# Moving the side jobs, sums and waits of a two-layer attention kernel to other places of its loop

**Trace summary.** How to read it: one execution, slowest core, us unless ns; L and a number is a source line. 1 busy time by engine, 2 the same in 40 slices (tenths; PEclk the granted TensorE clock), 3 DMA queues, 4 the chain that set the end, 5 groups by cost and what they waited for, 6 DMA issues and landing times. The chain is left out here.

```text
span 1277.0 us, 33870 instructions
## 1 busy us (share of the span) xinstructions
PE 1196.3 (94%) x13840; PEld 745.5 (58%) x13840; DVE 877.9 (69%) x1896; ACT 681.3 (53%) x1297; POOL 593.4 (46%) x611
## 2 busy tenths in 40 slices
PE   5889999999999999999976999999999999999997
PEld 4433444444443444443345787887878787787876
DVE  5866787777878777786635657576685757567665
ACT  2455667666666766665752544534454444445453
POOL 2056676676867667685732314223131413223131
PEclk9598999999999999999987999999999999999999
DMA  7634355453535545255031001010101001010100
GB/s 197 137 80 105 83 119 127 95 120 86 113 88 115 136 90 122 70 116 170 10 100 45 4 10 44 3 51 4 51 4 50 3 10 44 3 51 4 34 4 18
DMA packets 57994, 86.74 MB, mean 68 GB/s; under 512 B 8304, under 2 KB 38256, under 8 KB 57840
## 3 DMA queue, kind: packets, MB, share of 16 engines
q1 hardware_dynamic: 57840, 84.58, 27.3%
HBM read 50.40 MB, written 33.55 MB: 66 GB/s over the span
## 5 line engine op out<-in xcount | busy, mean ns | idle before, releaser
L979 DVE TENSOR_REDUCE negmax<-s_bank 128x1 f32<-128x512 f32 x512 | 331.7, 679 | 52.8 <-PE s_bank L670 52.8
L1143 POOL TENSOR_TENSOR room<-room 128x512 f32<-128x512 f32 x248 | 309.4, 1280 | 104.9 <-ACT room L820 104.9
L820 ACT ACTIVATE room<-t_bank 128x512 f32<-128x512 f32 x512 | 290.6, 599 | 87.6 <-PE t_bank L680 85.2
L670 PE MATMUL s_bank<-kst,qst 48*128 48x512 f32 x512 | 210.4, 484 | 21.0 <-DVE negmax L979 16.7
L680 PE MATMUL t_bank<-qst,kst 50*128 50x512 f32 x512 | 212.2, 476 | 9.7 <-ACT room L820 7.4
L680 PEld LDWEIGHTS t_bank<-qst,kst 50*128 50x128 f32 x512 | 84.1, 188 | 117.9 <-ACT room L820 65.2
L1857 POOL TENSOR_TENSOR win<-rt,apart 128x512 f32<-128x512 f32 x32 | 41.9, 1332 | 231.7 <-DVE rt L1687 231.7
L693 PE MATMUL a_bank<-room,v 128*32 128x512 f32 x1024 | 139.0, 615 | 0.0
L670 PEld LDWEIGHTS s_bank<-kst,qst 48*128 48x128 f32 x512 | 83.9, 193 | 48.6 <-DVE negmax L979 43.3
L1844 POOL TENSOR_TENSOR ex<-ex,rc 128x256 f32<-128x256 f32 x64 | 42.0, 655 | 141.8 <-DVE rc L1715 141.8
L1433 PE MATMUL pr<-xt_h,win_h 128*128 128x512 f32 x256 | 106.2, 415 | 0.5 <-issue 0.5
(11 more groups left out here) (247 smaller groups left out, 2266.2 us busy)
## 6 DMA issues: line engine op xcount, KB each, us to landing
park<-qk_h SPq DMA_DIRECT2D x128, 128.0 KB, 2.4
qst<-park SPq DMA_DIRECT2D x64, 192.0 KB, 3.8
kst<-park SPq DMA_DIRECT2D x64, 192.0 KB, 4.3
park<-qk_l SPq DMA_DIRECT2D x64, 128.0 KB, 2.4
room<-in_x SPq DMA_DIRECT2D x8, 512.0 KB, 5.7
xr<-in_x SPq DMA_DIRECT2D x8, 512.0 KB, 6.4
room<-x SPq DMA_DIRECT2D x8, 512.0 KB, 4.1
out<-so SPq DMA_DIRECT2D x32, 128.0 KB, 1.7
```

Source lines behind the costliest of these rows:

```text
L670: pe.matmul(s_bank[S_BANK[w]][:, :], qst[slot][rows, j, c * P:(c + 1) * P], kst[slot][rows, j, :], start=True, stop=True).then_inc(m.s_don ...
L820: act.activation(probs[:, c, j, :], t_bank[w % 2][:, :], ACT.Exp, scale=SCALE0).then_inc(m.exp_done, 1)
L979: dve.tensor_reduce(negmax[:, i_par, 2 * odd + j, c:c + 1], s_bank[S_BANK[w]][:, :], X, ALU.max, negate=True).then_inc(m.max_done, 1)
L1143: add = pool.tensor_tensor(sums[:, pair, h, :], probs[:, 2 * pair, h, :], probs[:, 2 * pair + 1, h, :], ALU.add)
```

**Timings so far.**

| | value |
|---|---|
| median of 3 runs | 1277.49 us (1276.27 to 1278.79) |
| profiled execution, its time / its span | 1278.79 / 1277.0 us |
| PE busy | 1196.3 us, 94% |
| DVE busy | 877.9 us, 69% |
| ACT busy | 681.3 us, 53% |
| POOL busy | 593.4 us, 46% |
| granted TensorE clock, mean | 0.967 |

**Reference program.**

```python
xn = _layernorm(x)
# layer 0 attention: 8 heads, two score maps each, F = 16
scores = einsum('bqhif,bkhif->ibhqk', qs, ks_) * F ** -0.5
atts = softmax(scores)
o = einsum('bhqk,bkhe->bqhe', atts[0] - diff_weight * atts[1], vs)
s = ((o * rsqrt(mean(o * o) + eps) * norm_w) @ Wo.T + bo) * (1.0 - diff_weight)
# layer 0 ffn: logits, top 2 of 8, softmax of the two, rank 16
g = _silu(SCALING * einsum('btr,bte,eor->bto', ce, gate, routed))
x = x + s * g
# layer 1: attention with distance embeddings, 16 heads, and a second gate
x = x + _L1_attn_ref(_layernorm(x), ...) * _silu(_L1_ffn_ref(...))
```

**Patch.** It moves work to other places, in five engine programs, and changes no operation. Side jobs get other slots and a slightly other order (both XT first, the next batch's first projection three places earlier, V before the last projection). Denominator steps go from units 1 and 7 of a quarter to units 3 and 7, the evacuation of the values from unit 8 to 9. Gate, normalisation and square operations move. In odd units `score_exp` is issued ahead of `score_max`, as in even ones. GpSimd adds the parts of the next x earlier and makes two residuals later, and the DMA program interleaves `place_max`, parks, fills and stores in another order.

```diff
-SLOTS = ((0, 1), (0, 3), (0, 5), (0, 7), (0, 9), (0, 13), (0, 15),
+SLOTS = ((0, 1), (0, 3), (0, 5), (0, 9), (0, 11), (0, 13), (0, 15),
          (1, 1), (1, 3), (1, 5), (1, 7), (1, 9), (1, 11), (1, 13), (1, 15),
-         (2, 1), (2, 5), (2, 7), (2, 9), (2, 13),
-         (3, 1), (3, 5), (3, 7), (3, 9), (3, 13), (3, 15))
-JOBS = (("XT", 1, 0), ("V", 0, 2), ("XT", 1, 1), ("M", 1, 1), ("V", 0, 3), ("TD", -1, 0), ("TA", -1, 0),
-        ("TA", -1, 1), ("TA", -1, 2), ("TA", -1, 3), ("M", 2, 0), ("PROJ", 4, 0), ("ZT", -1, 0), ("OT", -1, 0), ("OT", -1, 1),
+         (2, 3), (2, 5), (2, 9), (2, 11), (2, 14),
+         (3, 1), (3, 5), (3, 9), (3, 11), (3, 13), (3, 15))
+JOBS = (("XT", 1, 0), ("XT", 1, 1), ("V", 0, 2), ("M", 1, 1), ("V", 0, 3), ("TD", -1, 0), ("TA", -1, 0),
+        ("TA", -1, 1), ("PROJ", 4, 0), ("TA", -1, 2), ("TA", -1, 3), ("M", 2, 0), ("ZT", -1, 0), ("OT", -1, 0), ("OT", -1, 1),
         ("PROJ", 5, 0), ("WF", -1, 0), ("M", 3, 1), ("WF", -1, 1), ("WF", -1, 2),
-        ("PROJ", 6, 0), ("WF", -1, 3), ("M", 4, 0), ("PROJ", 7, 0), ("V", 1, 0), ("V", 1, 1))
+        ("PROJ", 6, 0), ("WF", -1, 3), ("M", 4, 0), ("V", 1, 0), ("PROJ", 7, 0), ("V", 1, 1))
 assert len(SLOTS) == len(JOBS) and tuple(sorted(SLOTS)) == SLOTS
 
-STATS, NORM_ENDS, NORMS = ((2, 11), (2, 12)), (2, 14), ((3, 10), (3, 11), (3, 12), (3, 14))
-GATE = ((1, 7), (1, 8), (1, 11), (1, 12), (1, 13), (1, 14), (1, 15), (2, 3), (2, 4), (2, 7), (2, 8), (2, 10),
-        (2, 15), (3, 0), (3, 2), (3, 3), (3, 4), (3, 6))
-GATE_EXP = (2, 13)
-SQUARES = ((1, 11), (1, 12), (1, 14), (2, 0))
-SUM_STEPS, EVAC_STEP, DEVAC = (1, 7), 8, (0, 11)
+STATS, NORM_ENDS, NORMS = ((2, 11), (2, 12)), (2, 13), ((3, 10), (3, 12), (3, 14), (3, 15))
+GATE = ((1, 5), (1, 6), (1, 7), (1, 13), (1, 14), (1, 15), (2, 5), (2, 6), (2, 7), (2, 13), (2, 14), (2, 15),
+        (3, 1), (3, 2), (3, 3), (3, 4), (3, 5), (3, 6))
+GATE_EXP = (3, 0)
+SQUARES = ((1, 11), (1, 12), (1, 13), (1, 14))
+SUM_STEPS, EVAC_STEP, DEVAC = (3, 7), 9, (0, 10)
...
+                place_max(i + 1, 1)
                 if b < B - 2:
                     load_x(b + 2)
...
-                place_max(i + 1, 1)
-                place_max(i + 2, 2)
-                if not last:
-                    park_parts(i + 4)
-                    fill_stacks(i + 4, 0)
-                    park_parts(i + 5)
-                    fill_stacks(i + 5, 1)
-                place_max(i + 3, 3)
-                for t in range(2):
-                    if b:
-                        store_x1(b - 1, t)
+                for hf in (1, 2):
+                    if not last:
+                        park_parts(i + 3 + hf)
+                        fill_stacks(i + 3 + hf, hf - 1)
+                    place_max(i + hf + 1, hf + 1)
+                if b:
+                    store_x1(b - 1, 0)
                 if not last:
                     park_parts(i + 6)
                     fill_stacks(i + 6, 2)
                 if b:
+                    store_x1(b - 1, 1)
+                if not last:
+                    place_max(i + 4, 0)
+                if b:
                     store_x1(b - 1, 2)
                 if not last:
-                    place_max(i + 4, 0)
                     park_parts(i + 7)
...
-                        if w % 2 == 0:
-                            score_exp(g, w, hf, HALF * b + hf)
+                        score_exp(g, w, hf, HALF * b + hf)
                         ahead = hf * UNITS + w + LEAD
                         if not (last and ahead >= HALF * UNITS):
                             score_max(g + LEAD, ahead % UNITS, ahead // UNITS % HALF, HALF * b + ahead // UNITS)
-                        if w % 2:
-                            score_exp(g, w, hf, HALF * b + hf)
...
+                if not last:
+                    add_parts(b + 1)
                 if not first:
                     add_maps(b - 1)
                 add_pair(b, 1, 0)
                 if not first:
                     rms_of(b - 1)
                 add_pair(b, 1, 1)
+                add_pair(b, 2, 0)
                 if not first:
                     residual(b - 1, 0)
-                add_pair(b, 2, 0)
-                if not first:
-                    residual(b - 1, 1)
-                if not last:
-                    add_parts(b + 1)
                 add_pair(b, 2, 1)
                 if b < B - 2:
                     rstd_of(b + 2)
                 if not first:
+                    residual(b - 1, 1)
                     residual(b - 1, 2)
```

**Estimate beforehand.** TensorE was taken as the limit of the layer-0 loop, busy 76.98 us of 80, with some 21 us idle to win. The terms gave 1277.5 - 4 - 6 + 4 = 1271.5 us, predicted as 1272, between 1261 and 1287.

**After the run.** Run time went up by 1.3%.

The changed kernel takes 1292.69 us, median of 4 (1291.41 to 1296.13); with it the kernel before took 1276.88 us. The ratio is 1.0129, 95% interval 1.0102 to 1.0155: slower by 1.3%, about 16 us.

The account below looks back on a forecast made before the run.

Parts of the forecast that it names:

- more slack: Layer-0 loop: M and first PROJ jobs get more slack, part of the 6 us gain from fewer waits for maxima.
- one bare slot: Slot (2, 1) without filler, burst at (2, 3): one wait of about 0.5 us per batch, 4 us lost.
- Denominators behind a value step: Layer-0 loop: all eight denominator steps of a batch follow a value step, where four did; gains 4 us.
- Exponential's scores first and gates spread: Odd units and gate places: late maxima no longer hold ScalarE's next tile; a third of the waits saved, 6 us.
- The strongest rival, 1289.5 us: Layer-0 loop: bursts starve ScalarE and VectorE; bare units cost 12 us beside 4, slack gains nothing; slower had chance 0.32.
- the two scores of a unit would still run side by side: Score matmuls in each unit: stopping was called possible but unlikely, as they sit in different row halves; no size given.

**Why the prediction was wrong.**

The prediction said 1272 us, faster; the kernel took 1292.69 us and was slower by a factor of 1.0129 (1.0102 to 1.0155). It lies outside the range of 1261 to 1287 us.

**The main cause is the new places of the side jobs.** With the first denominator step already at unit 3, the jobs were put from the old places to the new ones, together with the order of the DMA program that goes with them: the period of a batch went from 73.3 to 79.3 us and the time from 1268.46 to 1310.51 us. The rest of the change took part of that back and ended at 76.95 us, against 75.0 before. The account per batch: sums at unit 3, 73.3 - 75.0 = -1.7 us; job places with the DMA order, +6.0 us; all else, 76.95 - 79.3 = -2.35 us; sum +1.95 us, over 8 batches 15.6 us of the measured 15.8. Inside the changed kernel itself, moving three jobs apart, and nothing else, gave back 1.2 of these 1.95 us.

The split holds for this order of adding the parts, and another order would give other shares. With the jobs and the DMA order put back and all the rest left as changed, the kernel took 1300.35 us. That says little about the jobs, as it made a new mismatch: the DMA queue waited up to 11.5 us for a tile that GpSimd's changed order makes later, and behind one such wait TensorE stood 2.54 us.

**Two mechanisms make the cost of the places.** First, all side jobs share one bank, and a projection or XT job is emptied by ScalarE and then by VectorE (0.60 and 0.69 us). The change put three jobs only one pair of units, 0.7 us, behind such a job, and TensorE waited 0.75 us at each, 11.1 us in 400. Moving those three apart brought the period from 76.95 to 75.76 us, the time to 1285.57 us; making the same pairs in the old kernel brought its period from 75.0 to 77.6 us. Second, M went from beside the denominators at unit 7 to unit 9, where a longer job had been. Four units then have only 0.2 us of other work between them, while ScalarE has four tiles and an evacuation to do. Three such places added to the kernel with the sums at unit 3 made it 1.75 us a batch slower, 1286.86 against 1268.46 us, and TensorE's waits for ScalarE rose from 1.8 to 10.8 us of 400. That run also held a new pair of output jobs too close together, which waited 0.65 us a batch, so the price of the thin places alone is not shown; 1.7 of its 2.0 us of waits for ScalarE a batch stand in them. In the changed kernel TensorE waited 2.3 us a batch for ScalarE: 0.7 us in three of the thin places, 0.51 and 0.45 us at two places where no job at all stands between two pairs of units, and 0.6 us beside a transpose late in the second quarter. The two mechanisms are not simply additive: the waits for other engines partly take each other's place.

**The step that failed** is the one that read the later places of M and the earlier first projection as more slack, part of a gain of 6 us, and put the cost of the new places at one bare slot. It asked when a job's inputs are ready, and not when its bank is free again nor which engine lives on the time that the job takes. It priced one bare slot at 0.5 us a batch, and this was right in size (TensorE waited 0.51 us there for ScalarE), but the same look at the other slots would have found the close pairs, the thin places and a second bare one. In their place the runs showed three waits of 0.75 us a batch behind close jobs and 2.3 us a batch of waits for ScalarE, where the kernel before had 0.4.

**Denominators behind a value step, forecast at -4 us: right way, too small.** Alone this step gave -10 us (ratio 0.9935, 0.9911 to 0.9959). The value step is 0.12 us shorter, as read from the trace before, four more times a batch, which is 0.5 us; the period fell by 1.7 us, and TensorE's marked waits fell from 15.3 to 10.1 us of 400, about 1 us a batch, which the sum had not counted.

**Exponential's scores first and gates spread, forecast at -6 us.** The order of the scores gave nothing: alone on the old kernel 0.9998 (0.9979 to 1.0017), and taken out of the changed one the period stayed at 76.9 us. The waits for maxima did fall, from 12.2 to 1.1 us of 400 in the whole change, and came back as waits for ScalarE, from 2.0 to 11.5. The moved gates with the other small changes gave back 2.35 us a batch beside the new jobs; in this the evacuation of the values one unit later and GpSimd's order are included. Which of them gives it was not separated. The traces show one part: a gate operation of VectorE that overlaps a long one of GpSimd takes 1.98 us with the new jobs and the old gate places, and 0.18 us in the changed kernel.

**The strongest rival, 1289.5 us,** had ScalarE and VectorE run dry in bursts and TensorE wait in the bare units behind them. For ScalarE that came true, 11.5 us of waits in 400; for VectorE it did not, 1.1 us. Its time came within 3.2 us of the measured one, but in part by luck, as it did not have the close pairs, and it named the gates as a cost, which they were not beside the new jobs. That the two scores of a unit would still run side by side was right: their starts are 0.01 us apart or less in unhindered pairs.

**What to carry to other kernels.**

When jobs move between slots, write down for each not only when its inputs are ready but how long its output bank stays taken after it, all readers in turn, and leave at least that much other work before the next job on the bank (here 1.4 us, from the end of the projection's last matmul to the next job's start, with 0.7 us of work in it). Filler work on the busiest engine is also the time in which its consumers catch up, so spread it by length, not by number: here a 0.2 us job took the place of jobs of 1.1 to 1.6 us, and TensorE waited. Measure the parts of such a change one at a time by the loop's period, which is the same to 0.1 us in most of these traces; here one moved number gained 0.65% and was hidden by the rest. Before taking a part back alone, look for what it was matched with: a DMA queue that stores a tile before its other work waits as long as the engine that makes the tile takes.

**What was not expected of the hardware.**

A slow-clock stretch of about 4 us can come while TensorE is 89% busy: the granted clock was 1.00 from 330.0 to 340.6 us with TensorE busy 9.39 of 10.6 us, where no marked wait was longer than 0.75 us, and then 0.58 from 340.7 to 344.8 us. It cost 1.65 us of the period. The kernel with the new job places and the old small operations had more marked waits, 30.9 us from 160 to 560 us against 25.5, and its granted clock was 1.00 over these 400 us, against 0.98. So the sum of the waits does not decide it. What does stays open.

Eight value instructions take 1.00 us when another kind of matmul follows, and 0.88 us when eight denominator instructions follow. The cause stays open, though moving a step to use it gained, along with the waits it saved.

A VectorE operation on 128 x 32 elements took 1.98 us where it overlapped an operation of GpSimd on 128 x 1024, in two kernels; it ended at 313.56 and 321.09 us, and GpSimd's at 313.52 and 321.03 us. In the changed kernel, where the two do not meet, it takes 0.18 us. So the length of a small operation hung on what GpSimd did at the time, and its place in the loop decided that.
